# One operand of the maximum between two graph layers goes through PSUM, by way of ScalarE

## The edit

Before, both gathers of a tile count up one semaphore, and VectorE takes the maximum of the two rows from SBUF and writes it over the first. Now the first list's gather has a semaphore of its own. ScalarE copies the first row into a PSUM bank, `other`, in the same order two tiles ahead, as soon as the merge before has read that bank; VectorE takes the maximum of the second row and that bank and writes it over the second row. The bank comes from the turns of h, which have one bank for all batches where they had two in turn; TensorE therefore waits for the copy of the batch before (`hT_ready` of b, not b - 1).

```diff
-        landed = [sem(f"landed{t}") for t in range(BATCH)]
+        landed, first_landed = ([sem(f"{x}{t}") for t in range(BATCH)] for x in ("landed", "first_landed"))
...
-        turned = [ctx.enter_context(nc.psum_tensor(f"between_turned{k}", [P, W, P], F32)) for k in range(2)]
+        turned = ctx.enter_context(nc.psum_tensor("between_turned", [P, W, P], F32))
+        other = ctx.enter_context(nc.psum_tensor("between_other", [P, H], F32))
...
                     pool.indirect_dma_start(rows[:, t, n, :], None, mem.best_dram[n],
                                             bass.IndirectOffsetOnAxis(mem.last[n][:, tile:tile + 1], 0)
-                                            ).then_inc(landed[t], 16)
+                                            ).then_inc((first_landed, landed)[n][t], 16)
...
             def merge(tile):
                 t = tile % BATCH
-                dve.wait_ge(landed[t], (tile // BATCH + 1) * 32)
-                dve.tensor_tensor(rows[:, t, 0, :], rows[:, t, 0, :], rows[:, t, 1, :], ALU.max).then_inc(merged, 1)
+                dve.wait_ge(landed[t], (tile // BATCH + 1) * 16)
+                dve.wait_ge(copied, tile + 1)
+                dve.tensor_tensor(rows[:, t, 1, :], rows[:, t, 1, :], other[:], ALU.max).then_inc(merged, 1)
...
+            def copy_first(tile):
+
+                t = tile % BATCH
+                act.wait_ge(first_landed[t], (tile // BATCH + 1) * 16)
+                reach(act, merged, tile)
+                act.copy(other[:], rows[:, t, 0, :]).then_inc(copied, 1)
...
+            copy_first(0)
+            copy_first(1)
             for tile in range(until):
+                if tile + 2 < s.tiles:
+                    copy_first(tile + 2)
                 for b, first, size in lagging(tile, 2):
...
-                    act.copy(hT[:, b % 2, 0:size], turned[b % 2][:, 0:size]).then_inc(hT_ready, 1)
+                    act.copy(hT[:, b % 2, 0:size], turned[:, 0:size]).then_inc(hT_ready, 1)
...
-                    turn = pe.transpose(best_bank[tile % 2][:, c, :], rows[:, tile % BATCH, 0, c * P:(c + 1) * P],
+                    turn = pe.transpose(best_bank[tile % 2][:, c, :], rows[:, tile % BATCH, 1, c * P:(c + 1) * P],
                                         mem.ident)
...
                     pe.wait_ge(h_ready, first + size)
-                    reach(pe, hT_ready, b - 1)
+                    reach(pe, hT_ready, b)
                     for t in range(size):
-                        turn = pe.transpose(turned[b % 2][:, t, :], h[:, b % 2, t, :], mem.ident)
+                        turn = pe.transpose(turned[:, t, :], h[:, b % 2, t, :], mem.ident)
```

More of the change, by code:

```diff
@@ L1547, in nodes_between_layers @@
                              "parts_ready"))
-        best_turned, agg_ready, y_ready, y_added = (
-            sem(x) for x in ("best_turned", "agg_ready", "y_ready", "y_added"))
+        copied, best_turned, agg_ready, y_ready, y_added = (
+            sem(x) for x in ("copied", "best_turned", "agg_ready", "y_ready", "y_added"))
         measured, moments_made, rooted, inverted, shifted = (
             sem(x) for x in ("measured", "moments_made", "rooted", "inverted", "shifted"))
-        landed = [sem(f"landed{t}") for t in range(BATCH)]
+        landed, first_landed = ([sem(f"{x}{t}") for t in range(BATCH)] for x in ("landed", "first_landed"))
         message_stored, own_stored = ([sem(f"{x}{k}") for k in range(2)] for x in ("message_stored", "own_stored"))
```

## The computation

```python
h = relu(layernorm(x))
z = relu(h[dst] @ fc_w + fc_b)                   # 200,000 x 512, one row for an edge
agg = maximum(segment_max(z, src, n_nodes), 0)   # 12,500 x 512
x = x + concatenate([h, agg], 1) @ weights       # the part of h is added elsewhere
h = relu(layernorm(x))                           # into the second layer
msg = relu(concatenate([h[src], edge_attr], 1) @ W_msg + b_msg)
mean = segment_sum(msg, dst) / maximum(counts, 1)
x = x + relu(layernorm(concatenate([h, mean], 1) @ W_upd + b_upd) * gamma + beta + h)
```

## Where the time went without the edit

| what | value |
| --- | --- |
| time, median of 3 runs | 4647.07 us (4645.34 to 4647.18) |
| the profiled execution's own time | 4647.55 us |
| its span | 4645.8 us |
| mean granted TensorE clock | 0.912 of full speed |
| busy: TensorE matmul, VectorE, ScalarE, GpSimd | 74%, 55%, 26%, 71% of the span |
| first and last gather of the stretch between the layers | 2232.2 and 2493.9 us from the span's start |

### One profiled run, no edit

The page is one execution under the profiler, slowest core; times in us unless marked ns, Lnnn a source line. Parts: engine busy times, 40 slices in busy tenths (PEclk is TensorE's granted clock), DMA queues, the critical chain, the costliest instruction groups (busy, mean ns, idle before and its releaser), DMA issues. The chain is left out here.

```text
span 4645.8 us, 56069 instructions
## 1 busy us (share of the span) xinstructions
PE 3431.7 (74%) x14280; PEld 2079.8 (45%) x14280; DVE 2570.3 (55%) x5705; ACT 1208.4 (26%) x3291; POOL 3302.2 (71%) x3449
## 2 busy tenths in 40 slices
PE   1288898888989999999677666666666666666654
PEld 0144444444444444444565444444444444444433
DVE  8788788878666666666464333333333333333337
ACT  7211111111222222222364222222222222222223
POOL 0177777777777777777675777777777777777765
PEclk9999999999999999999898888888888888888865
DMA  4177777777777777777685555555555555555534
GB/s 128 55 254 259 259 260 258 266 259 258 261 262 260 266 264 261 261 266 262 198 247 177 166 159 161 159 158 163 160 160 159 160 159 162 159 159 160 162 105 122
DMA packets 375325, 933.04 MB, mean 201 GB/s; under 512 B 86814, under 2 KB 155078, under 8 KB 324968
## 3 DMA queue, kind: packets, MB, share of 16 engines
q1 hardware_dynamic: 197432, 562.76, 33.7%
q0 software_dynamic: 118784, 263.15, 21.2%
q10 hardware_dynamic: 58800, 103.64, 6.1%
HBM read 389.92 MB, written 539.28 MB: 200 GB/s over the span
## 5 line engine op out<-in xcount | busy, mean ns | idle before, releaser
L1050 POOL DMA_INDIRECT e_rows<-h_dram,index x1564 | 1519.5, 972 | 667.0 <-issue 476.1
L1315 POOL DMA_INDIRECT e_rows<-message_dram,index x1548 | 1461.9, 944 | 501.2 <-issue 471.8
L1099 DVE SCALAR_TENSOR_TENSOR e_best<-e_best,mask,e_z 128x512 f32<-128x512 f32 x1564 | 1168.6, 747 | 514.8 <-PE e_z L1135 415.4
L1135 PE MATMUL e_z<-fc_w,e_hT 128*128 128x512 f32 x3128 | 1440.9, 602 | 0.0
L1422 DVE SCALAR_TENSOR_TENSOR e_total<-e_total,mask,e_message 128x128 f32<-128x128 f32 x1564 | 544.2, 348 | 1318.1 <-ACT e_message L1392 1252.6
L1362 PE MATMUL e_z<-e_rows,ident_wide 128*128 128x512 f32 x750 | 519.6, 781 | 603.1 <-DMA e_rows<-message_dram,index 602.6
L1135 PEld LDWEIGHTS e_z<-fc_w,e_hT 128*128 128x128 f32 x3128 | 571.0, 193 | 562.1 <-issue 480.8
L1171 ACT COPY e_hT<-e_turned 128x512 f32<-128x512 f32 x391 | 229.1, 586 | 1666.4 <-PE e_turned L1127 1631.4
L1365 PEld LDWEIGHTS e_z<-wm_attr,e_attrT 128*128 128x128 f32 x3128 | 520.5, 237 | 241.6 <-issue 241.6
L1392 ACT ACTIVATE e_message<-e_z 128x512 f32<-128x512 f32 x391 | 227.6, 582 | 1270.0 <-PE e_z L1365 1258.2
L1365 PE MATMUL e_z<-wm_attr,e_attrT 128*128 128x128 f32 x3128 | 516.4, 320 | 0.0
(11 more groups left out here) (185 smaller groups left out, 2265.2 us busy)
## 6 DMA issues: line engine op xcount, KB each, us to landing
best_dram<-e_best SPq DMA_DIRECT2D x391, 1024.0 KB
result_dram<-e_total ACTq DMA_DIRECT2D x391, 256.0 KB
e_attr<-in_edge_attr_dram SPq DMA_DIRECT2D x391, 224.0 KB
side_sync_rows<-message_dram SPq DMA_DIRECT2D x2048, 0.5 KB
e_rows<-h_dram,index POOLq DMA_INDIRECT x1564
e_rows<-message_dram,index POOLq DMA_INDIRECT x1548
e_attr<-in_edge_attr_dram SPq DMA_DIRECT2D x391, 30.0 KB
h_dram<-h SPq DMA_DIRECT2D x14, 448.0 KB
```

What stands on the lines that cost most here:

```text
L1050: pool.indirect_dma_start(rows[:, ch, j, :], None, mem.h_dram, bass.IndirectOffsetOnAxis(mem.index[edges.n][:, c + j:c + j + 1], 0)).then_ ...
L1099: dve.scalar_tensor_tensor(best[:, ch, j, :], state, mem.mask[edges.n][:, c + j:c + j + 1], z[j][:], ALU.add, ALU.max).then_inc(scanned, 1)
L1135: pe.matmul(z[j][:], hT[:, k, j, :], mem.fc_w[:], start=True, stop=True).then_inc(z_ready[j], 1)
L1315: pool.indirect_dma_start(rows[:, ch, j, :], None, mem.message_dram, bass.IndirectOffsetOnAxis(mem.index[BY_DST][:, c:c + 1], 0)).then_inc ...
```

## Timing with the edit

Change in run time: +0.84%.

The changed kernel takes 4686.03 us, median of 4 runs (4684.72 to 4688.63), against 4647.12 us for the kernel before: ratio 1.0084, 95% interval 1.0066 to 1.0101. It is 39 us slower. The profiled executions have spans of 4682.9 and 4645.8 us, 37.1 us apart.

The account below looks back on a forecast made before the run. The prediction took the ring ScalarE, TensorE, VectorE, ScalarE to set the pace, 10.69 us a batch. Copies, 1.4 us, and the single bank, 0.2 us, made 1.6 us x 24.5 batches = 39 us: 4,685 us, range 4,660 to 4,706.

Parts of the forecast that it names:

- the ring: Between the layers, ScalarE, TensorE, VectorE and back to ScalarE were claimed to set the pace, 10.69 us a batch.
- GpSimd's gathers look like the limit, but the ring sets the pace: Between the layers, 196 back-to-back gathers seem GpSimd's limit, but VectorE waited for rows only 6 times in 68 merges.
- GpSimd's 17.8 us may come back, off the ring: Between the layers, VectorE no longer reading two SBUF rows may return 17.8 us lost to lengthened gathers, off the ring.
- The sum: Over the stretch between the layers, 1.6 us a batch times 24.5 batches was claimed to add 39 us, 0.8%.
- Three copies on the ring at 0.48 us, 1.4 us a batch: On ScalarE between the layers, three of a batch's four 128x512 copies were claimed to add 3 x 0.48 = 1.4 us.
- the fourth: On ScalarE between the layers, the copy ahead of the root was claimed to fall into its wait for moments.
- The wait for the merge through the single bank, 0.2 us: Between the layers, ScalarE waiting for the merge before it was estimated to add 0.2 us a batch.
- Giving up the second bank for the turns of h costs nothing: Between the layers, the second bank for the turns of h, idle most of a period, was claimed free to give up.

## Looking back

### Why the prediction came out where it did

- The main cause: ScalarE's copies stand in the ring of ScalarE, TensorE and VectorE, each of which waits for the one before, and this ring sets the pace between the layers. With copies that nothing reads, and the maxima taken from two SBUF rows as before, a batch of four tiles takes 11.98 us (the whole kernel 4682.64 us, beside 4655.62 for the kernel before); without the copies, and with one operand of every maximum in PSUM, 10.68 (the kernel before: 10.69). That is 28.6 us in 22 batches. The single PSUM bank adds 0.57 us a batch, because one copy in four then waits for the merge (the taking of the maximum) before it; with two banks in turn the 22 batches take 12.9 us less. The short gathers give back 3.6 us. 28.6 + 12.9 - 3.6 = 37.9 us, against 37.6 between the same two points of the traces before and after, and 39 us in the times.
- "GpSimd's gathers look like the limit, but the ring sets the pace": right. The sign was that VectorE waited for rows in 6 of 68 merges, while ScalarE waited for moments in every batch. With all gathers near 0.95 us and no copies the kernel moved by a ratio of only 0.9993 (0.9983 to 1.0003), and the ring kept its pace, 10.68 us. It was a near tie, though: between 2300 and 2480 us, eight gathers of the kernel before with the 0.30 us ahead of each took 10.69 us, just the ring's batch, and without lengthening they would take 8 x (0.95 + 0.30) = 10.0. So the lengthening mostly filled time that the ring left to GpSimd.
- "GpSimd's 17.8 us may come back, off the ring": they came back, 203.2 us of gathers to 185.3, and went into waits for free buffers, 56.4 us. The lost time of GpSimd was no measure of what its cure is worth. The sum counted nothing for it; 3.6 us were to be had, in three batches that had waited for rows. That all of the 17.8 us came back is in part luck of phase. It was not "a few" gathers that were lengthened but 57 of 196 over 1.0 us, and 18 of these, some 4.3 us, had begun inside the addition of beta to h, which also reads two SBUF operands and which the change leaves in place. In the change no gather began inside one; in the kernel with two banks for the copied rows 18 did and took 1.22 to 1.39 us.
- "Three copies on the ring at 0.48 us, 1.4 us a batch": the three and their place are right, and so is the fourth, hidden in ScalarE's wait before the root of the normalisation. Each took 0.51 us, but 0.27 us of slack ahead of the last projection of a batch swallowed part: 1.29 us.
- "The wait for the merge through the single bank, 0.2 us": the mechanism was right, the size was not. It is 0.57 us with its wait and the lost overlap; with two banks it is gone. The prediction had seen that the merges come late, behind the addition of parts (the bias added to h's two products), but its 0.2 us was worked out from no row: it did not place the copy in time against the merge.
- "Giving up the second bank for the turns of h costs nothing": right: the kernel with one such bank and no copies keeps the pace, 10.68 us a batch.
- The sum, 1.44 and 0.2, taken as 1.6 us a batch, in 24.5 batches: the terms missed by -0.15 us (copies, 1.44 and 1.29), +0.37 us (the bank, 0.2 and 0.57) and -0.16 us (3.6 us of the gathers over 22 batches, not counted), and so nearly cancelled: 1.71 us a batch was measured; and that showed in 22 batches, not in 24.5. The forecast was 4,685 us, the time 4,686 us: much of that closeness is luck, and what carried it was the choice of what sets the pace.

### What to carry to other kernels

Before work is moved off one engine to relieve another, ask who waits for whom in that stage: an engine that is busy without a break may still not set the pace, when its consumers seldom wait for it. On a ring of engines each instruction put into an in-order program costs its spacing, less any slack that follows it, unless it falls where that engine waits anyway; count the places one by one along one period of the timeline. A buffer handed over through a single bank can make the writer wait for the reader as well, and the size of that wait is read by placing writer and reader in time, not from the mean of either.

The Trainium skill, in "Perfetto Trace Analysis", section "Optimizing Scalar/DVE Operations", says that moving work to ScalarE may make sense where VectorE is saturated. Here VectorE was busy 31.35 of 50 us between 2400 and 2450 us before, and ScalarE 31.27: neither was saturated, and both were on the ring.

### What the runs showed of the hardware

A gather is lengthened when it begins shortly after VectorE has begun an instruction with two SBUF operands. In the five traces 111 gathers took over 1.0 us, and every one had begun inside such an instruction of 128x512 values, a merge of two SBUF rows or the addition of beta to h; 88 began inside a merge with one operand in PSUM, and none of these took more than 0.95 us. In the timeline before, a merge of two SBUF rows, and a gather that starts 0.23 us into it:

```profile
2250.89 0.69 DVE L1583 TENSOR_TENSOR between_rows<-between_rows 128x512 f32<-128x512 f32 x1 [1.74 <-DMA between_rows<-best_dram,last]
2251.12 1.28 POOL L1574 DMA_INDIRECT between_rows<-best_dram,last  x1 [0.30 <-issue]
```

After the change, a merge with one operand in PSUM, and a gather that starts 0.25 us into it:

```profile
2247.73 0.67 DVE L1585 TENSOR_TENSOR between_rows<-between_rows,between_other 128x512 f32<-128x512 f32 x1
2247.98 0.95 POOL L1575 DMA_INDIRECT between_rows<-best_dram,last  x1 [0.30 <-issue]
```

With the copies made but not read (merges from SBUF again), a gather that starts 0.12 us before such a merge:

```profile
2445.03 0.95 POOL L1576 DMA_INDIRECT between_rows<-best_dram,last  x1 [0.30 <-issue]
2445.15 0.69 DVE L1586 TENSOR_TENSOR between_rows<-between_rows 128x512 f32<-128x512 f32 x1
```

With two banks for the copied rows (merges from PSUM), a gather that starts 0.11 us into the addition of beta to h:

```profile
2448.15 0.67 DVE L1621 TENSOR_TENSOR h_beta<-between_h,beta 128x512 f32<-128x512 f32 x1
2448.26 1.38 POOL L1575 DMA_INDIRECT between_rows<-best_dram,last  x1 [0.30 <-issue]
```

1.28 and 1.38 us against 0.95 us, and no lengthening of either instruction where the gather starts first. So the order of the starts counts, and the mean of the gathers moves with the phase of the two programs. The Trainium skill, "SBUF — State Buffer", section "Who interferes with whom", says that a VectorE instruction with two SBUF inputs contends with a GpSimd instruction that reads SBUF, and one with at most one SBUF input, outside the two-port performance modes, does not. For a gather, which reads its row numbers from SBUF, the traces agree where VectorE starts first: 1.28 us beside the first kind, 0.95 us beside the second. Where the gather starts first they show no contention: 0.95 us for the gather and 0.69 us for the merge. The kernel felt little of all this: of 17.8 us of lengthening in the kernel before, 3.6 us reached its time between the layers.
